# The denominators of a linear attention formed on ScalarE, and a new order of VectorE's pieces

**Profiler page.** One profiled execution on the slowest core, in us unless ns is written; L12 is line 12 of the kernel. 1 busy time (PEld: TensorE's weight loads), 2 busy tenths in 40 slices (PEclk: granted clock), 3 DMA queues, 4 the chain that ended last, 5 costly groups with the idle time before them and its releaser, 6 DMA issues.

```text
span 1011.6 us, 20470 instructions
## 1 busy us (share of the span) xinstructions
PE 928.0 (92%) x5230; PEld 800.2 (79%) x5230; DVE 836.3 (83%) x2884; ACT 600.6 (59%) x1633; POOL 632.1 (62%) x832
## 2 busy tenths in 40 slices
PE   4999999999999845999999959999999999999997
PEld 3787788788788734899999938888888888888876
DVE  4789999999999875655555539999999999999998
ACT  4666766666676511644444436666666666666664
POOL 5447777777777678100000058888888888888885
PEclk9999999999999956999999969999999999999999
DMA  2123344443333236898878633333333333333331
GB/s 65 48 74 120 121 142 150 143 146 126 122 125 117 93 109 215 264 298 260 258 248 265 227 116 104 103 104 103 104 104 105 101 105 106 103 105 104 91 105 37
DMA packets 106297, 137.53 MB, mean 136 GB/s; under 512 B 13762, under 2 KB 93634, under 8 KB 106180
## 3 DMA queue, kind: packets, MB, share of 16 engines
q1 hardware_dynamic: 87348, 83.98, 26.7%
q0 software_dynamic: 17408, 50.35, 16.4%
q10 hardware_dynamic: 1424, 1.84, 0.5%
HBM read 70.06 MB, written 66.06 MB: 135 GB/s over the span
## 4 chain that ended last, share of the span: by engine, by line
PE 55%; DVE 26%; POOL 8%; issue 6%; ACT 2%; DMA 2%; SPq 1%; POOLq 0%; DVEq 0%; ACTq 0%
PE bank L1395 15%; PE bank L1396 15%; PE bank L1397 15%; PE bank L1402 5%; DVE phi L1085 4%; DVE attn L1097 2%; DVE kvm L1118 2%; POOL sorted_x L701 2%; DVE stats L1125 2%; POOL row_y L776 2%; DVE stats L970 2%; DVE zden L1094 1%; PE bank L1421 1%; PE bank L1592 1%; PE bank L1598 1%
## 5 line engine op out<-in xcount | busy, mean ns | idle before, releaser
L1395 PE MATMUL bank<-wo_hi,split_lo 128*128 128x512 f32 x512 | 213.7, 417 | 1.5 <-DVE split_lo L1363 1.4
L1396 PE MATMUL bank<-wo_lo,split_hi 128*128 128x512 f32 x512 | 202.8, 396 | 0.0
L1397 PE MATMUL bank<-wo_hi,split_hi 128*128 128x512 f32 x512 | 202.2, 395 | 0.0
L776 POOL DMA_INDIRECT row_y<-sorted_y,pair_now x128 | 131.5, 1027 | 32.1 <-issue 22.9
L769 POOL COPY pair_now<-pair_at 128x2 uint32<-128x2 uint32 x64 | 12.2, 191 | 176.9 <-SPq L574 176.9
L900 ACT ACTIVATE h<-bank,rwo 128x256 f32<-128x256 f32 x256 | 107.2, 472 | 25.0 <-PE bank L1397 15.9
L1234 DVE TENSOR_TENSOR split_lo<-bank,split_hi 128x256 fp32r<-128x256 f32 x144 | 60.8, 422 | 68.6 <-ACT split_hi L861 67.1
L1397 PEld LDWEIGHTS bank<-wo_hi,split_hi 128*128 128x128 f32 x512 | 96.9, 189 | 22.5
L1395 PEld LDWEIGHTS bank<-wo_hi,split_lo 128*128 128x128 f32 x512 | 97.1, 190 | 20.6 <-DVE x L1332 1.6
L1332 DVE SCALAR_TENSOR_TENSOR x<-bank,rwo,x 128x256 f32<-128x256 f32 x256 | 111.1, 474 | 1.1 <-PE bank L1397 1.0
L1332 DVE SCALAR_TENSOR_TENSOR qk_e<-bank,rwo,qk_e 128x256 f32<-128x256 f32 x256 | 110.9, 474 | 0.3 <-PE bank L1397 0.2
(11 more groups left out here) (212 smaller groups left out, 2538.3 us busy)
## 6 DMA issues: line engine op xcount, KB each, us to landing
sorted_y<-row_y SPq DMA_DIRECT2D x36, 384.0 KB, 3.1
sorted_y<-w_attn SPq DMA_DIRECT2D x36, 384.0 KB, 3.2
row_x<-sorted_x SPq DMA_DIRECT2D x72, 128.0 KB, 2.9
h_rows<-h SPq DMA_DIRECT2D x64, 128.0 KB, 1.7
row_x<-h_rows SPq DMA_DIRECT2D x64, 128.0 KB, 3.5
out_h<-row_x SPq DMA_DIRECT2D x64, 128.0 KB, 2.1
phi<-sorted_x SPq DMA_DIRECT2D x36, 128.0 KB, 2.9
qk_neg<-sorted_x SPq DMA_DIRECT2D x36, 128.0 KB, 3.0
```

Of the source, the lines that this page charges most:

```text
L776: pool.indirect_dma_start(out=row_y[:, 2 * tile.p + n, :], out_offset=None, in_=sorted_y, in_offset=offsets(pair_now[tile.q][:, n:n + 1])) ...
L1395: pe.matmul(ps, left[1][c], right[0][c], start=(c == 0), stop=False)
L1396: pe.matmul(ps, left[0][c], right[1][c], start=False, stop=False)
L1397: last = pe.matmul(ps, left[0][c], right[0][c], start=False, stop=(c == n - 1))
```

**Starting point.**

| what | value |
|---|---|
| median of 3 runs | 1015.23 us |
| profiled execution, its own time | 1013.34 us |
| span of its profile | 1011.6 us |
| TensorE busy | 928.0 us (92%) |
| VectorE busy | 836.3 us (83%) |
| ScalarE busy | 600.6 us (59%) |
| GpSimd busy | 632.1 us (62%) |
| VectorE, 200 to 300 us | 94.05 of 100 us |
| TensorE, 200 to 300 us | 92.71 of 100 us |
| ScalarE, 200 to 300 us | 67.57 of 100 us |
| granted TensorE clock, 200 to 300 us | 1.00 |

**Reference program.**

```python
h = _L0_tok_ref(x, ...)                       # embedding, 256 channels
h = h + _L0_attn_ref(_layernorm(h), ...)      # the stage of the change
h = h + _L0_ffn_ref(_layernorm(h), ...)       # experts: two pairs per token

# _L0_attn_ref, H = 16 heads of D = 16
qkv = (x @ W_qkv + b_qkv).reshape(b, s, 3, H, D)
q, k, v = (qkv[:, :, 0], qkv[:, :, 1], qkv[:, :, 2])
pq, pk = (_phi(q), _phi(k))                   # _phi = elu + 1
kv = jnp.einsum('bshd,bshm->bhmd', pk, v)
z = 1.0 / (jnp.einsum('bshd,bhd->bsh', pq, pk.sum(axis=1)) + 1e-06)
attn = jnp.einsum('bshd,bhmd,bsh->bshm', pq, kv, z)
```

**Change tried.** The addition of the small constant to the denominators moves from VectorE (`tensor_scalar`) to the head of ScalarE's step (`activation` with Identity and a bias, whose constant is a new column of `eps`). VectorE's pieces are the same otherwise, in another order: the reciprocal, then `x1_lo`, then the attention; the addition to h after the first half of `kvm`; and the expert weights' `weight_lo` between the second statistics and their aggregation, where it stood ahead of `phi` before.

```diff
-        eps = sb("eps", [P, 3])
+        eps = sb("eps", [P, 4])
...
+            pool.memset(eps[:, 3:4], DEN_EPS).then_inc(consts_ready, 1)
...
+            def denominators(tile):
+                after(act, "attn_sums", tile)
+                after(act, "attn_z", tile.shift(-1))
+                act.activation(den[:, :, :], ps_sums[:, :, P:NUMW], ACT.Identity, bias=eps[:, 3:4]
+                               ).then_inc(done["attn_den"], 1)
+
             def step1(i):
+                if i.shift(2).inside(B):
+                    denominators(i.shift(2))
                 tile = i.shift(3)
                 if tile.inside(B):
...
+            def attention_inverses(tile):
+                after(dve, "attn_den", tile)
+                dve.reciprocal(zden[:, :, :], den[:, :, :]).then_inc(done["attn_z"], 1)
...
+            def second_moments(tile):
+                after(dve, "ln2_stats", tile)
+                dve.bn_aggr(moments[:, tile.c + 3, 1, :], stats[:, 2 * tile.p + 1, :]
+                            ).then_inc(done["ln2_moments"], 1)
...
-                for n in weights_at(i.c - 1):
-                    weight_lo(dve, n)
                 if phi_tile.inside(B):
...
                 if attn_tile.inside(B):
-
-                    after(dve, "attn_sums", attn_tile)
-                    dve.tensor_scalar(den[:, :, :], ps_sums[:, :, P:NUMW], DEN_EPS, None, ALU.add
-                                      ).then_inc(done["attn_den"], 1)
-                if attn_tile.inside(B):
-                    after(dve, "attn_den", attn_tile)
-                    dve.reciprocal(zden[:, :, :], den[:, :, :]).then_inc(done["attn_z"], 1)
...
+                    attention_inverses(attn_tile)
                 if x1_tile.inside(B):
                     after(dve, "x1_T", x1_tile)
                     dve.tensor_tensor(x1T_s[1], ps_x1[:, 0:C], x1T_s[0].bitcast(F32), ALU.subtract
                                       ).then_inc(done["x1_lo"], 1)
+                if attn_tile.inside(B):
+                    attention_formed(attn_tile)
...
                     dve.tensor_tensor(kvm[:, :, 0:P], ps_kv[:, :, 0:P],
                                       head_mask[:, :].unsqueeze(1).broadcast_to([P, G, P]), ALU.mult)
+                if attn_tile.inside(B):
+                    residual_added(attn_tile)
...
                 if attn_tile.inside(B):
-                    after(dve, "h2", attn_tile)
-                    dve.bn_stats(stats[:, 2 * i.p + 1, :], h2[attn_tile.p][:, :]).then_inc(done["ln2_stats"], 1)
-                    after(dve, "ln2_stats", attn_tile)
-                    dve.bn_aggr(moments[:, attn_tile.c + 3, 1, :], stats[:, 2 * i.p + 1, :]
-                                ).then_inc(done["ln2_moments"], 1)
+                    second_stats(attn_tile)
+                for n in weights_at(i.c - 1):
+                    weight_lo(dve, n)
+                if attn_tile.inside(B):
+                    second_moments(attn_tile)
```

More of the change, by code:

```diff
@@ L331, in build @@
         o_added = sem("o_added")
-        N_CONSTS = 15
+        N_CONSTS = 16
         def quad_done(eng, step, g):
@@ L1063, in rows_placed, with attention_formed, residual_added, second_stats @@
                 dve.tensor_copy(position_u[:, tiles, :], pair_in_x[:, tiles, :]).then_inc(done["position_index"], 1)
+            def attention_inverses(tile):
+                after(dve, "attn_den", tile)
+                dve.reciprocal(zden[:, :, :], den[:, :, :]).then_inc(done["attn_z"], 1)
+            def attention_formed(tile):
+                after(dve, "attn_z", tile)
+                dve.tensor_tensor(attn[:, :].rearrange("p (g h d) -> p g h d", g=G, d=D),
+                                  ps_sums[:, :, 0:P].rearrange("p g (h d) -> p g h d", d=D),
+                                  zden[:, :, :].unsqueeze(3).broadcast_to([P, G, HG, D]), ALU.mult
+                                  ).then_inc(done["attn"], 1)
+            def residual_added(tile):
+                landed_half(dve, h2_stored, tile.shift(-2))
+                after(dve, "x2_normed", tile.shift(-2))
+                after(dve, "attn", tile)
+                dve.tensor_tensor(h2[tile.p][:, :], h[tile.c % 8], attn[:, :], ALU.add).then_inc(done["h2"], 1)
+            def second_stats(tile):
+                after(dve, "h2", tile)
+                dve.bn_stats(stats[:, 2 * tile.p + 1, :], h2[tile.p][:, :]).then_inc(done["ln2_stats"], 1)
+            def second_moments(tile):
+                after(dve, "ln2_stats", tile)
+                dve.bn_aggr(moments[:, tile.c + 3, 1, :], stats[:, 2 * tile.p + 1, :]
+                            ).then_inc(done["ln2_moments"], 1)
             def step1(i):
@@ L1107, in step1 @@
                     dve.bn_aggr(moments[:, ln1_tile.c, 0, :], stats[:, 2 * i.p, :]).then_inc(done["ln1_moments"], 1)
[L1108 to L1113, removed]
                 if phi_tile.inside(B):
@@ L1119, in step1 @@
                                       head_mask[:, :].unsqueeze(1).broadcast_to([P, G, P]), ALU.mult)
+                if attn_tile.inside(B):
+                    residual_added(attn_tile)
+                if phi_tile.inside(B):
                     dve.tensor_tensor(kvm[:, :, P:NUMW], ps_kv[:, :, P:P + 1].broadcast_to([P, G, HG]),
```

**Outcome.** New time over old: 1.133, so slower.

The changed kernel takes 1149.61 us (median of 4 runs, 1149.11 to 1151.72) against 1015.01 us: a ratio of 1.133, interval 1.131 to 1.1349, or 134.6 us more. The profiled execution took 1150.0 us, its span 1148.3 us.

The account below looks back on a forecast made before the run. The prediction took VectorE and an equally fast loop through three engines as the bound, with den's delay lengthening the loop to about 6.75 us: 64 tiles at an extra 1.4 us, 90 us on 1015.01, gave 1105 us, range 1080 to 1125.

Parts of the forecast that it names:

- What bounds the stage: Where the change acts: VectorE busy about 5.4 us a tile, a TensorE-ScalarE-VectorE loop as fast, with 0.27 us to spare.
- den holds qk_neg: Head of ScalarE's step: qk_neg held until den has run, about 1.45 us later; period about 6.75 us against 5.3 to 5.5.
- VectorE's saved time turns into waiting for qk_e: On VectorE: the estimated 0.4 us a tile saved becomes waiting for qk_e, as the period grows to about 6.75 us.
- One longer period for all tiles, 64 times 1.4 us, 90 us: Stage of the change: each of 64 tiles takes an extra 1.4 us, 90 us in all.
- VectorE without den and in a new order as a gain of 0.4 us a tile, some 25 us by itself: On VectorE: losing den and reordering saves 0.4 us a tile; if VectorE alone sets the pace, 990 us; faster: chance 0.05.
- The later stages untouched: Stages after the 64-tile one: the change leaves their time as it was.

**Why the prediction was wrong.**

The forecast was 1105 us (1080 to 1125), slower with a chance of 0.92; measured were 1149.6 us. The direction and the main cause were right, the size was not. The main cause is the place of den on ScalarE: put alone into the kernel before, at the head of ScalarE's step, it costs 94.0 us (1109.1 against 1015.1). The other 40 us came with VectorE's new order on top of it: a drop of TensorE's granted clock, 33.3 us, and a longer wait of the ranking, about 7 us. (The ranking is a pair of small products on TensorE that ranks tokens within experts; every fourth step opens with it, ahead of the attention's sums that den reads.)

- **What bounds the stage.** The forecast saw VectorE nearly full and, beside it, a loop through TensorE's query and key product, ScalarE's qk_neg and qk_e, and VectorE's phi that turns just as fast. That held in so far as nearly nothing of den's delay was absorbed: from the first to the last qk_neg a step took 5.36 us on average in the kernel before and 6.84 with den's move alone, 1.48 more, where the forecast had a delay of 1.45.
- **den holds qk_neg.** The forecast: ScalarE works in order, so qk_neg, whose operand is ready early, is held until the attention's sums have come and den has run; the period becomes about 6.75 us. Measured: 6.72 us, in the changed kernel's shorter steps and in the kernel with den's move alone. In the trace of the changed kernel qk_neg's operand is there at 258.06 us (last matmul of the product, 257.67 + 0.39), and qk_neg starts at 260.78, 0.17 us after den starts. The Trainium skill ("TensorE: Matmul & The Clock Gate", "Architectural detail: the array is 16× 32×32, not 1× 128×128") states that ScalarE and VectorE are strict first in, first out; this trace agrees, with those 2.7 us for which a ready instruction stood behind den.
- **VectorE's saved time turns into waiting for qk_e.** That held: VectorE idles 119.8 us ahead of phi, against 8.0 us in the kernel before.
- **One longer period for all tiles, 64 times 1.4 us, 90 us.** This is the step that failed: the term was too small. It takes one step, without the ranking and at full clock, for all of them. From the thirteenth step on only one step in four is 6.72 us. The others are 7.76, where the ranking's products wait for VectorE ahead of the sums, and 8.28 and 7.96, where the granted clock has fallen to a mean of 0.79. The clock's share was measured by a run: with TensorE's waiting filled by 12 matmuls a step that nobody reads, the clock was 1.00 between 71.5 and 450 us, against 0.90 in the changed kernel, and the kernel took 1116.3 us, 33.3 less. The step times agree: thirteen pairs of 8.28 and 7.96, each 2.8 us above two steps of 6.72, are 36 us. The 7.2 us from there to the 1109.1 of den's move alone fit the ranking's steps, 7.76 against 7.18 us, some 14 times 0.58, or 8 us. These three parts (94.0, 7.2, 33.3) are differences from one run to the next, so that they add up to the loss proves nothing; what bears them out is the step times. Den's move alone took 1105.9 and 1112.3 us in its two runs, so the first two parts are known to some 3 us only. The forecast had no term for the clock, though it made TensorE wait longer in each step, and none for the ranking.
- **VectorE without den and in a new order as a gain of 0.4 us a tile, some 25 us by itself.** Wrong in sign. With den left on VectorE, the new order alone takes 1046.3 us, 31.2 more than before; with den on ScalarE behind qk_e, so that VectorE is rid of it too, 1058.3. In the trace of the order alone a piece that waits for ScalarE (x1_lo, the rest of the turned x beside its rounded part split_hi, for that split_hi, 0.64 to 0.78 us) stands ahead of the attention and all that follows from it, while ScalarE's next x, three pieces ahead of its split_hi, waits for the centers (the shift of the normalization, formed from the statistics) at the end of that same sequence. With the attention put back ahead of x1_lo only some 9 us returned; how the rest divides between the moved weight_lo and the moved addition was not measured. Beside den's move this loss mostly hides, since VectorE has time to spare at 6.72 us a step; it shows in the ranking, whose counts VectorE delivers 5.18 us after the start of phi in most steps of the changed kernel, and 4.61 with den's move and the old order. That it is the order which makes the ranking wait rests on the traces: with the new order alone it waits 12 times between 71.5 and 360 us, 6.9 us in all; with den's move alone it does not wait in the first thirteen steps that open with it.
- **The later stages untouched.** That held: from the first to the last qk_neg the stage grew from 337.7 to 475.5 us, by 137.7, which is all of the 136.7 us between the two profiled spans (1011.6 and 1148.3) and 1 us more.

Two runs bound the main cause from the other side. With den kept on ScalarE but moved behind qk_e, the changed kernel takes 1058.3 us, 91.3 less, and the falls of the clock go nearly all with it (0.99 between 71.5 and 345 us); it is then 12.0 us above the 1046.3 of the order alone. So forming den on ScalarE costs 12 us there, and doing it ahead of qk_neg costs the rest.

**What to carry to other kernels.**

Before an instruction is put at the head of an in-order engine's step, ask when its operand is ready, and what ready work will stand behind it: 0.17 us of work cost 94 us here, since it waited for something that was ready 1.3 us later than what its successor needed (the sums at 204.40 us, the query and key product at 203.11, in the trace of the kernel before). An order that separates dependent pieces on one engine is only as good as the piece that comes between; if that piece waits for another engine, all behind it waits too. Here a piece between the second statistics and their aggregation starts 0.35 us behind the statistics, where the aggregation itself started 0.45 behind them: a tenth of a microsecond to be gained, against waits of 0.64 to 0.78 ahead of x1_lo. When a forecast makes TensorE wait longer, look for steps that add a second wait, and price the chance that the clock falls there as a term of its own.

**What the runs showed of the hardware.**

TensorE's clock fell although its longest wait between 99 and 490 us of the changed kernel was 1.75 us. With den's move alone, TensorE waits 1.74 us ahead of the turn of x in its steps and the clock stays at 1.00 over 378 us of the profiled execution. In the changed kernel the steps before the pattern sets in have about the same wait, and between 31 and 99 us they run at 1.00, too, also around the one in which the ranking waits 0.33 us. Where the ranking adds 0.53 to 0.73 us of waiting to it in one step, the clock is down to a mean of 0.78 to 0.79 in each of the two steps that follow, in all thirteen patterns of four; where the ranking is moved away but the 1.74 us stay, the clock falls about once in eleven steps. Within such steps 512-column matmuls start 0.42 us apart, and 0.23 outside. So the second wait was what made the falls regular here; why the clock fell now and then without it, and not with den's move alone, stays open.

The Trainium skill ("TensorE: Matmul & The Clock Gate", "Part 1: The HAM clock gate") gives the clock two levels, 1.2 GHz and 2.4 GHz. The trace agrees in that these two spacings stand nearly two to one, and in that a step with a mean between them shows both: in the step from 269.07 to 277.00 us the starts are first 0.42 apart and then, from 274.64 us on, 0.23.
